# TensorE multiplies the unit matrix by itself in five waits of a fused attention stack

## What was changed

A helper `unread` multiplies the 128x128 unit matrix by itself into a bank of PSUM, in fp32, a given number of times. What it writes is overwritten before anything reads that bank. The helper waits for nothing. It is called ahead of five waits of TensorE: 5 times ahead of the transposes of the norm of `mlp1` and 3 times behind them, 3 times ahead of the first stacked keys of the latent attention, 3 times behind the projection ahead of `mlp3`, and 9 times ahead of the first product of `mlp3`.

```diff
+def unread(nc, n, bank, ident):
+
+    for i in range(n):
+        nc.tensor.matmul(bank[:, 0:P], ident, ident, start=True, stop=True)
...
 # ProjectedRms.tensor
                 if d == KC - 1:
                     ins.then_inc(self.projected, 1)
+        unread(self.nc, 3, self.ps_sum, self.ident)
         pe.wait_ge(self.share_ready, 1)
         for c in range(KC):
             pe.wait_ge(self.squared, c + 1)
...
 # latent_attention
+    FIRST_STACK = JOBS[2]
...
         for job in jobs_at(-2):
+            if job == FIRST_STACK:
+                unread(nc, 3, psS[:, 0], ident)
             make(job)
...
 # MLP
-    def tensor(self, pe, before_second):
+    def tensor(self, pe, before_second, fills):
         nc, w, RING, LAG, nt = self.nc, self.w, self.RING, self.LAG, self.nt
         tokens = nt * P
+        unread(nc, fills[0], self.psH[:, 0], self.normed.ident)
         self.normed.tensor(pe)
+        unread(nc, fills[1], self.psH[:, 0], self.normed.ident)
         pe.wait_ge(w.w1_in, 16)
         pe.wait_ge(w.w2_in, 16)
         pe.wait_ge(*self.normed.hT_ready(KC))
...
-                mlp1.tensor(pe, [(one.copied, 2)])
+                mlp1.tensor(pe, [(one.copied, 2)], (5, 3))
                 single.tensor(pe)
                 latent.tensor(pe)
-                mlp3.tensor(pe, [])
+                mlp3.tensor(pe, [], (0, 9))
```

## What the kernel has to compute

```python
x = layernorm(gqa(x, ctx) @ Wo + x)                     # L0: 32 heads of 8 features
for i in (1, 2):                                        # L1: two wide layers, 16 heads of 128
    h = layernorm(x)
    x = x + cross_attention(h, ctx, wq[i], wk[i], wv[i], bias_k[i], bias_v[i]) @ wo[i]
h = layernorm(x)
x = x + gelu(h @ w_fc1 + b_fc1) @ w_fc2 + b_fc2         # L1: MLP, 1024 hidden features
x = x + alpha * attention(x @ w_q, ctx @ w_k, ctx @ w_v) @ w_o          # L2: one head
a = latent_attention(x, concat(ctx, x), mask) @ out_w + out_b + x       # L3: 16 heads of 16
h = a * rsqrt(mean(a * a) + eps) * postnorm_w
out = gelu(h @ mlp_w1 + mlp_b1) @ mlp_w2 + mlp_b2 + x   # L3: MLP, 1024 hidden features
```

## Baseline

| | us |
|---|---|
| median of 3 runs (317.83 to 337.04) | 319.09 |
| the profiled execution | 321.53 |
| its span, on the slowest core (core 5) | 319.7 |

### One profiled run, no edit

How to read it: one execution, slowest core, us unless ns; L and a number is a source line. 1 busy time by engine, 2 the same in 40 slices (tenths; PEclk the granted TensorE clock), 3 DMA queues, 4 the chain that set the end, 5 groups by cost and what they waited for, 6 DMA issues and landing times.

```text
span 319.7 us, 6611 instructions; the slowest of 8 cores (314.1 to 319.7 us)
## 1 busy us (share of the span) xinstructions
PE 289.5 (91%) x2322; PEld 257.7 (81%) x2322; DVE 212.4 (66%) x575; ACT 199.6 (62%) x536; POOL 153.1 (48%) x201
## 2 busy tenths in 40 slices
PE   6889998987999999999889999989979999888775
PEld 5677776677989999999777999979868877665565
DVE  0489999489768877884787787777540045877320
ACT  8589999466756666665677567656453244866241
POOL 8364970657766778778166677473920000000000
PEclk9979999999999999999999999999997999999969
DMA  5899259064656655655437645991425000000000
GB/s 142 197 341 308 55 197 250 23 160 128 201 155 210 218 153 196 225 184 180 118 115 229 193 140 163 310 306 65 132 59 205 0 0 0 2 0 2 2 0 17
DMA packets 10514, 44.62 MB, mean 140 GB/s; under 512 B 1137, under 2 KB 2161, under 8 KB 9202
## 3 DMA queue, kind: packets, MB, share of 16 engines
q1 hardware_dynamic: 7890, 30.04, 30.2%
q0 software_dynamic: 2448, 13.63, 14.7%
q10 hardware_dynamic: 144, 0.52, 0.6%
HBM read 44.06 MB, written 0.13 MB: 138 GB/s over the span
## 4 chain that ended last, share of the span: by engine, by line
PE 33%; POOL 23%; DMA 14%; DVE 13%; issue 11%; ACT 5%; SPq 0%; POOLq 0%; DVEq 0%; ACTq 0%
POOL wide_qkv L1329 9%; DMA wide_qkv<-in_qkv 6%; PE banks L1226 5%; DMA learned_value_rows<-in_bias_v 4%; POOL wide_qkv_last L1329 3%; PE banks L1235 3%; PE banks L1656 3%; POOL wide_wo L1312 3%; POOL value_rows L2127 3%; PE banks L1542 2%; DMA wide_qkv_last<-in_qkv 2%; DMA first_a<-in_first_a 2%; PE banks L501 2%; PE banks L1639 2%; DVE wide_Pr L1835 2%
## 5 line engine op out<-in xcount | busy, mean ns | idle before, releaser
L1735 ACT ACTIVATE banks<-banks,wide_nmax 128x257 f32<-128x257 f32 x64 | 28.6, 446 | 43.1 <-DVE wide_nmax L1825 43.1
L1329 POOL TENSOR_TENSOR wide_qkv<-wide_qkv_full,wide_qkv 128x768 fp32r<-128x768 f32 x22 | 40.0, 1844 | 3.0 <-DMA wide_qkv<-in_qkv 2.9
L1488 POOL TENSOR_TENSOR shared<-wide_v_full,shared 128x512 fp32r<-128x512 f32 x16 | 20.6, 1285 | 29.4 <-ACT shared L1728 29.4
L1614 PE MATMUL banks<-shared 128*128 128x258 f32 x192 | 29.7, 286 | 4.3 <-DVE wide_Pr L1835 2.6
L952 ACT ACTIVATE gqa_Sm<-gqa_Sm,gqa_nmax 128x256 f32<-128x256 f32 x64 | 31.9, 502 | 2.1 <-DVE gqa_nmax L1066 1.8
L1639 PE MATMUL banks<-shared 128*128 128x256 f32 x192 | 30.2, 292 | 0.0
L1614 PEld LDWEIGHTS banks<-shared 128*128 128x128 f32 x192 | 25.4, 189 | 5.3 <-DVE wide_Pr L1835 3.0
L1835 DVE TENSOR_SCALAR wide_Pr<-banks,wide_rec 128x256 f32<-128x256 f32 x64 | 28.0, 479 | 1.1
L1656 PE MATMUL banks<-wide_wo,wide_ctxT 128*128 128x256 f32 x192 | 26.3, 284 | 0.8 <-DVE wide_ctxT L1846 0.8
L1825 DVE TENSOR_REDUCE wide_nmax<-banks 128x1 f32<-128x257 f32 x64 | 24.4, 418 | 3.7 <-PE banks L1614 3.6
L1656 PEld LDWEIGHTS banks<-wide_wo,wide_ctxT 128*128 128x128 f32 x192 | 24.0, 188 | 2.8 <-issue 1.5
(11 more groups left out here) (246 smaller groups left out, 741.0 us busy)
## 6 DMA issues: line engine op xcount, KB each, us to landing
wide_qkv_full<-in_qkv SPq DMA_DIRECT2D x16, 768.0 KB, 5.3
wide_qkv<-in_qkv POOLq DMA_DIRECT2D x11, 768.0 KB, 6.7
wide_wo_full<-in_wo SPq DMA_DIRECT2D x16, 256.0 KB, 4.2
wide_qkv_last<-in_qkv POOLq DMA_DIRECT2D x5, 768.0 KB, 5.6
value_rows<-in_bv SPq DMA_DIRECT2D x2, 1024.0 KB, 12.4
learned_value_rows<-in_bias_v SPq DMA_DIRECT2D x2, 1024.0 KB, 16.2
mlp_w<-in_w_fc SPq DMA_DIRECT2D x2, 1024.0 KB, 12.9
mlp_w<-in_mlp_w SPq DMA_DIRECT2D x2, 1024.0 KB, 7.4
```

The costliest lines, as they stand in the source:

```text
L1329: pool.tensor_tensor(self.qkv[g % self.QKV_RING][:, 1, piece], self.qkv_full[:, g % 2, piece], self.qkv[g % self.QKV_RING][:, 0, piece].bi ...
L1614: ins = nc.tensor.matmul(psS[:, n % RING, 0:self.KW], qk[:, h % QK, x, qt * P:(qt + 1) * P], qk[:, h % QK, y, S:S + self.KW], start=(x, y) ...
L1735: nc.scalar.activation(psS[:, n % RING, 0:self.KS], psS[:, n % RING, 0:self.KS], ACT.Exp, bias=self.nmax[:, n % 4:n % 4 + 1], accum_out=se ...
```

## A guess before measuring

It took TensorE's lowered clock after the norm waits to set the slowest core's end. Core 7 ending near 316.8 us meant 2.9 us gained, less 0.2 us overrun: 319.1 becomes 316.4 us, 8 times in 10 between 314.5 and 318.6.

## Measured

Change in run time: -1.0%.

The kernel became faster: its median fell from 318.69 to 314.82 us. The ratio of the times is 0.9895 with a 95% interval of 0.9873 to 0.9918, which is a gain of 2.6 to 4.0 us of 318.69. 318.69 us is the median of the six runs of the kernel before, and 3.87 us lie between the two medians. Four single executions, two of the kernel before and one each of two experiments, took 337 to 347 us and are left out of the ratios. The profiled execution took 315.94 us, with a span of 314.1 us on the slowest core.

The account below looks back on a forecast made before the run.

Parts of the forecast that it names:

- The clock falls in the waits, and the products stop that.: Norm waits of TensorE: granted clock behind them 0.57 and 0.50 on core 5, 1.00 on cores with short times.
- The two drops cost 1.68 and 2.77 us on core 5.: Core 5: first twelve matmuls after the 1.10 and 0.73 us waits lose 1.68 us; last MLP loses 2.77 us.
- The products overrun their waits by some 0.2 us in all.: Filled waits on the path: 9 products take 2.1 of 2.19 us, 5 take 1.2 of 1.10, 3 take 0.7 of 0.73.
- Core 7 then sets the end, at 316.8 us, so the slowest core gains only 2.9 us.: End of kernel: core 7, with only part of the second drop, becomes slowest; gain 2.9 us, less 0.2 us overrun.
- the 315.3 us at which the sum had it end: Core 5's end if both drops vanish: 319.7 - 1.68 - 2.77 = 315.3 us.
- core 7's own loss: Last MLP on core 7: its first twelve matmuls took 2.90 us instead of 1.58, only part of the second drop.

## Review

### Why the prediction was right, and which term was mis-sized

The main cause of the gain is the granted clock of TensorE. When the waits of the two norms stood empty, it fell to half on many cores, and the fp32 matmuls of the MLP behind them started at 1.2 GHz. With unread products of 128 columns in those waits it stayed at 2.4 GHz. In the three profiled kernels in which the wait of 2.19 us ahead of the last MLP held no wide products (before, the first norm's products alone, one column each), 20 of 24 cores lost 1.4 to 3.0 us in that MLP; in the three in which it held nine, 0 of 24 did. In the first MLP 5 of 24 cores lost 1.6 to 1.7 us in the three kernels without wide products in the waits of its norm, and 0 of 24 in the three with them. With the same number of products cut to one column the kernel took 318.78 us, as long as before (ratio 1.0006), though TensorE had as many instructions and weight loads, and six of eight cores lost in the last MLP. That control excludes the filled queue and the weight loads as the cause there; in the first MLP, where losses are rarer, one of eight lost.

Point by point:

- *The clock falls in the waits, and the products stop that.* Right. From 308 to 312 us core 5 had a granted clock of 0.50 before, and behind the filled wait the changed kernel has 1.00. The mean over the whole span overstates this: core 5 went from 0.978 to 1.000, but part of the 0.978 is its drop near the start, which the change does not touch.
- *The two drops cost 1.68 and 2.77 us on core 5.* Right. The changed kernel has 15.2 us in the first MLP instead of 16.88 and 5.8 us in the last one instead of 8.57, and the stages between them kept their lengths to 0.03 us.
- *The products overrun their waits by some 0.2 us in all.* The sum held 0.2 us and the trace shows none, although the products were no shorter than put (nine took 2.17 us, put at 2.1). The norm ahead of the first MLP takes 5.3 us before and after, the heads 44.4, the last norm (from the last projection to the last MLP) 5.0. An idle time in the rows is counted from the modelled end of a matmul, but the next one starts before that: the first unread product of core 5 began at 234.04 us, while the row before it (start 232.32, length 1.89) ends at 234.21. The wait that could be filled there was thus longer than the row says, by about 0.2 us.
- *Core 7 then sets the end, at 316.8 us, so the slowest core gains only 2.9 us.* This is the step that failed, by size: the gain after the overrun was put at 2.7 us, and the medians give 318.69 - 314.82 = 3.87 us. (The interval of the ratio, 2.6 to 4.0 us, just reaches down to 2.7.) In the one execution read, core 7 had come late out of the wide layers (their last group of products started at 236.43 us), and that lateness was carried over as if it belonged to the kernel. It did not come again: in the 47 other core traces of the six kernels profiled, the same point lies at 231.5 to 234.8 us, and core 7 of the changed kernel ended at 312.9 us. The 234.8 us is that of core 5 of the same execution, the core that the sum started from; it had lost time near the start of the kernel (a granted clock of 0.79 from 16 to 24 us), so the 315.3 us at which the sum had it end was high as well. In the changed kernel it ended at 311.7 us. A smaller slip is core 7's own loss: the sum took 1.32 us from its first twelve matmuls, the whole stage lost 7.25 - 5.80 = 1.45.

What made core 7 late can be read in large part in its timeline of before: a wait for weights in a wide layer.

```profile
209.29 0.88 PE L1614 MATMUL banks<-shared 128*128 128x258 f32 x6
212.66 0.74 PE L1542 MATMUL banks<-cT_high,wide_qkv 128*128 128x256 f32 x4 [2.49 <-POOL wide_qkv L1329]
```

GpSimd prepares that tile from a transfer, and on this core its longest wait for such a transfer was 3.7 us (0.5 us on core 6). TensorE stood for 2.49 us, and the stretch from 200 to 220 us shows a granted clock of 0.91 on this core (1.00 on core 6), so this wait too was followed by a slower clock. Why that transfer was late in that execution was not tried.

A sum that goes by the usual core instead, worked out after the result, fits both medians to 0.3 us. A core that leaves the wide layers at about 232.5 us and loses in both MLPs ends at 232.5 + 5.3 + 16.9 + 44.4 + 5.0 + 8.6 + 4.5 = 317.2 us; with the 1.8 us that the time has beyond the span (321.53 against 319.7) this is 319.0. Without the losses it ends at 232.5 + 5.3 + 15.2 + 44.4 + 5.0 + 5.8 + 4.5 = 312.7, or 314.5 us. The difference of 4.5 us is the sum of the two losses. The measured gain is 0.6 us less, as it would be if some executions had no core with two losses, and the clocks of the further runs of the kernel before bear that out. Of the 21 that the ratios count, 17 had a slowest core with a mean granted clock of 0.983, the value of core 3 of the profiled execution, which lost in both MLPs; they took 318.1 to 319.5 us. In the other four no core stood below 0.988, the value of a core that lost in the last MLP alone; they took 317.1 to 317.5 us. The mean does not say where a core lost, so one of the two losses can also be that near the start.

How the parts combine is shown in part. With the products around the first norm alone the ratio to the kernel before is 0.9983 (0.9965 to 1.0001, 318.0 us), with those of the last stage alone 0.9928 (0.9902 to 0.9955, 316.04 us), with all of them 0.9895 (0.9873 to 0.9918, 314.82 us). The last MLP's loss falls on nearly all cores, so taking it away moves the slowest one. The first MLP's falls on few, and taking it away alone brought less than the 1.7 us that it costs such a core, since the cores that lost in the last MLP then set the end. Whether it brings more once the last MLP's loss is gone is not shown: the two gains alone, 0.2% and 0.7%, add up to 0.9%, and the interval of the whole, 0.8% to 1.3%, holds that sum.

### What to carry to other kernels

When a group of matmuls behind a wait takes longer on some cores than on others, compare its rows with the granted clock before looking for a new wait: here the loss sat in the work after the wait and was booked as busy time. A wait of TensorE that other engines set can be filled with unread products at no cost if they end before the wait does: here nine of 128 columns filled 2.19 us without moving the first product behind it, products of one column kept no clock, and widths between were not tried. Where the metric is the slowest of several cores, add up the losses of a usual core rather than of the one that happened to be last, and do not expect a fix to bring in the time what it saves on one core while other cores still lose elsewhere.

### What the runs showed of the hardware that was not expected

- A busy TensorE was no sign of a kept clock. With one-column products core 1 was shown busy for 2.70 of 2.70 us, and the granted clock of that stretch was 0.71, of the next 0.50.
- The same wait lets the clock fall on one core and not on another. Before, the norm ahead of the first MLP took 5.29 to 5.31 us on every core, and three of eight came out of it at the lower clock; the wait of 2.19 us ahead of the last MLP cost clock on seven of eight. The Trainium skill's page "TensorE: Matmul & The Clock Gate", section "What's actually happening", calls the window of the clock gate free-running; the trace agrees in so far as identical stages came out either way.
- Waits of 0.6 to 0.9 us strewn through 44 us of the two heads cost no time behind them: that stretch took 44.38 to 44.43 us in all 48 core traces, 32 of them with none of these waits filled.
- A loss of clock remains near the start of the kernel. In 4 of the 48 core traces the granted clock between 16 and 24 us was 0.79 instead of 1.00. It was so on the slowest core of the kernel before, and on that of the changed kernel, which left the wide layers at 233.90 us where the others did at 231.5 to 232.6. What lets the clock fall there was not tried.
